# An interaction network on one core: loads of the first chunk reordered, leftover pairs regrouped, gathers spread over 15 tiles

**Profiler page.** The page is one execution under the profiler, slowest core; times in us unless marked ns, Lnnn a source line. Parts: engine busy times, 40 slices in busy tenths (PEclk is TensorE's granted clock), DMA queues, the critical chain, the costliest instruction groups (busy, mean ns, idle before and its releaser), DMA issues.

```text
span 1345.5 us, 21705 instructions
## 1 busy us (share of the span) xinstructions
PE 1266.1 (94%) x5782; PEld 984.9 (73%) x5782; DVE 1027.9 (76%) x3308; ACT 761.2 (57%) x2607; POOL 1091.3 (81%) x1088
## 2 busy tenths in 40 slices
PE   2289899999999999999999999999999999999998
PEld 2257676787768877688767877688776887778787
DVE  4068698778977788777877879777887878977883
ACT  2146565546655566555655566555665556655673
POOL 7658888888888888888888888888888887765573
PEclk9699999999999999999999999999999999999999
DMA  9542231322313142222313223131231314121000
GB/s 268 95 134 57 36 107 41 87 60 32 112 30 84 51 87 72 52 71 36 100 49 87 55 32 109 27 94 52 54 105 23 93 34 99 57 84 57 1 1 1
DMA packets 127371, 91.77 MB, mean 68 GB/s; under 512 B 84120, under 2 KB 89760, under 8 KB 126992
## 3 DMA queue, kind: packets, MB, share of 16 engines
q1 hardware_dynamic: 117012, 87.46, 24.5%
q0 software_dynamic: 9984, 2.58, 2.7%
q10 hardware_dynamic: 252, 0.34, 0.1%
HBM read 86.53 MB, written 3.81 MB: 67 GB/s over the span
## 4 chain that ended last, share of the span: by engine, by line
PE 74%; POOL 14%; DVE 6%; issue 4%; DMA 1%; ACT 1%; SPq 0%; POOLq 0%; DVEq 0%; ACTq 0%
PE y L532 17%; PE y L534 17%; PE y L533 17%; PE l L504 10%; POOL e_land L413 7%; PE tl L557 5%; PE gr L543 4%; POOL psum L430 4%; DVE acc L928 3%; POOL psum L434 2%; POOL total L439 1%; PE tl L578 1%; DVE pairs L879 1%; PE gr L495 1%; DMA x0p<-x_scratch 1%
## 5 line engine op out<-in xcount | busy, mean ns | idle before, releaser
L748 ACT ACTIVATE prods<-y,e_sc 128x128 f32<-128x128 f32 x2048 | 585.6, 376 | 501.0 <-PE y L534 314.5
L928 DVE SCALAR_TENSOR_TENSOR acc<-y,e_sc,acc 128x128 f32<-128x128 f32 x2688 | 738.5, 342 | 163.6 <-PE y L534 161.4
L532 PE MATMUL y<-w1hi,x1hi 128*128 128x512 f32 (+1 forms) x1280 | 582.7, 455 | 18.1 <-DVE acc L928 13.9
L534 PE MATMUL y<-w1hi,x1lo 128*128 128x512 f32 (+1 forms) x1280 | 495.8, 387 | 0.0
L533 PE MATMUL y<-w1lo,x1hi 128*128 128x512 f32 (+1 forms) x1280 | 495.1, 387 | 0.0
L430 POOL TENSOR_TENSOR psum<-psum,prods 128x512 f32<-128x512 f32 x256 | 348.7, 1362 | 97.3 <-ACT prods L748 70.1
L413 POOL DMA_INDIRECT e_land<-in_tbl,ids_sb x312 | 308.2, 988 | 88.6 <-issue 63.5
L532 PEld LDWEIGHTS y<-w1hi,x1hi 128*128 128x128 f32 x1280 | 241.4, 189 | 103.7 <-issue 24.9
L533 PEld LDWEIGHTS y<-w1lo,x1hi 128*128 128x128 f32 x1280 | 241.5, 189 | 69.7 <-issue 28.5
L534 PEld LDWEIGHTS y<-w1hi,x1lo 128*128 128x128 f32 x1280 | 240.3, 188 | 49.4
L504 PE MATMUL l<-pairs,w0t 128*128 128x512 f32 x384 | 196.5, 595 | 0.0
(11 more groups left out here) (94 smaller groups left out, 593.0 us busy)
## 6 DMA issues: line engine op xcount, KB each, us to landing
x0s<-x_scratch SPq DMA_DIRECT2D x160, 256.0 KB, 3.3
x0r<-x_scratch SPq DMA_DIRECT2D x64, 252.0 KB
x0a<-x_scratch SPq DMA_DIRECT2D x32, 256.0 KB, 6.4
x0l<-x_scratch SPq DMA_DIRECT2D x180, 28.0 KB
e_land<-in_tbl,ids_sb POOLq DMA_INDIRECT x312
gram<-in_L_rec_W SPq DMA_DIRECT2D x2, 2496.0 KB, 12.7
x_scratch<-e_land SPq DMA_DIRECT2D x32, 104.0 KB
x0p<-x_scratch SPq DMA_DIRECT2D x32, 78.0 KB
```

The costliest lines, as they stand in the source:

```text
L532: pe.matmul(bank[:, 0:w], lhsT=hi, rhs=w1hi[:, cols], start=True, stop=False)
L534: pe.matmul(bank[:, 0:w], lhsT=lo, rhs=w1hi[:, cols], start=False, stop=True).then_inc(ready, 1)
L748: ins = act.activation(prods[:, e, j * H:(j + 1) * H], bank[:, j * H:(j + 1) * H], ACT.Copy, scale=e_sc[:, q % 2, d, k * JB + j:k * JB + j ...
L928: ins = dve.scalar_tensor_tensor(a, yj, x, a, ALU.mult, ALU.add)
```

**Old kernel.**

- time, median of 3: 1345.09 us
- profiled execution, its time: 1347.33 us
- profiled execution, its span: 1345.5 us
- TensorE matmul busy: 1266.1 us, 94%
- GpSimd busy: 1091.3 us, 81%
- VectorE busy: 1027.9 us, 76%
- ScalarE busy: 761.2 us, 57%

**Reference program.**

```python
e = jnp.stack([tbl_f[ids[:, f]] for f in range(39)], axis=1)   # (1024, 39, 16), as X0
Xi = X0
for W, b in ((W0, b0), (W1, b1), (W2, b2)):                    # H = 128 each
    Xi = jnp.einsum('hjk,bjd,bkd->bhd', W.reshape(H, 39, Fi), X0, Xi) + b[None, :, None]
    res.append(Xi.sum(axis=2))
h = jnp.concatenate([*res, dense_ctx], axis=1)
h = jnp.maximum(h @ W_top1 + b_top1, 0.0)
h = jnp.maximum(h @ W_top2 + b_top2, 0.0)
y = h @ W_top3
```

**Modification.** Three parts. First, x0p(0) is the first load after the stores of batch tile 0, and x0r(0) moves from the sync engine's queue to ScalarE's, ahead of x0l(0). Second, the pairs are divided anew: x0r takes fields 32 to 37 with all 20 shifts (120 rows, before 7 fields with 18 shifts, 126 rows), and the left-over pairs are the 20 of field 38 (before 14 of fields 32 to 38). The left-over rows of a pair of chunks are loaded with 8 DMAs of 120 rows per operand in all, before with 12 DMAs of 84; the sums for W0 take 160 VectorE instructions, before 50. Third, the 39 gathers for a batch tile are done by twos and threes, 18 in tiles 9 to 15 of one batch tile and 21 in tiles 0 to 7 of the one that follows; before, 15 were done in tiles 11 to 15 and 24 in tiles 0 to 7, by threes. Tile 8 has none in the kernel after; tiles 8 to 10 had none before. GpSimd's wait for the stores moves from tile 11 to tile 9 with them.

```diff
-J_REST, S_REST = F - J_WIDE, 18
-S_LEFT = SHIFTS - S_REST
-N_LEFT = J_REST * S_LEFT
-LEFT_AT = (0, 32, 64)
+J_REST = F - 1 - J_WIDE
+N_LEFT = SHIFTS
 LEFT_CHUNKS = 2
+
+LEFT_UP, LEFT_LOW, LEFT_REM = (20, 104), (0, 40), (64, 84)
+
+LEFT_ROWS = (((0, 2), (64, 1)), ((40, 1), (84, 2)))
+LEFT_LOADS = 2 * sum(len(rows) for rows in LEFT_ROWS)
+
+LEFT_LOW_ROWS = (slice(0, 20), slice(32, 64))
 T_FULL = T_WIDE + 1
 T0 = T_FULL + 1
 W0_TILES = T_FULL + LEFT_CHUNKS
-LEFT_LOADS = 2 * LEFT_CHUNKS * len(LEFT_AT)
...
-GATHERS = 3
-EARLY = 5
-EARLY_FIELDS = GATHERS * EARLY
+
+EARLY_AT = {9: 2, 10: 3, 11: 2, 12: 3, 13: 2, 14: 3, 15: 3}
+LATE_AT = {0: 3, 1: 2, 2: 3, 3: 2, 4: 3, 5: 3, 6: 3, 7: 2}
+EARLY_FIELDS = sum(EARLY_AT.values())
...
-    places = [(s // S_WIDE * P + s % S_WIDE, S_WIDE, 0, J_WIDE)]
-    if s < S_REST:
-        places.append((T_WIDE * P + s, S_REST, J_WIDE, J_REST))
-    else:
-        for c in range(LEFT_CHUNKS):
-            for at in LEFT_AT:
-                places.append(((T_FULL + c) * P + at + c * N_LEFT + s - S_REST, S_LEFT, J_WIDE, J_REST))
+    places = [(s // S_WIDE * P + s % S_WIDE, S_WIDE, 0, J_WIDE), (T_WIDE * P + s, SHIFTS, J_WIDE, J_REST)]
+    for c in range(LEFT_CHUNKS):
+        for at in (LEFT_UP[c], LEFT_LOW[c], LEFT_REM[c]):
+            places.append(((T_FULL + c) * P + at + s, 1, F - 1, 1))
     return places
...
-        def left_load(q, n):
-
-            n, c = divmod(n, LEFT_CHUNKS)
-            block, operand = divmod(n, 2)
-            at = LEFT_AT[block] + c * N_LEFT
-            row, step = ((J_WIDE, 0), (J_WIDE + S_REST, ROW))[operand]
-            return x0l[at:at + N_LEFT, operand, :], x0_rows(row, q + c, [ROW, J_REST], [step, S_LEFT])
+        def left_loads(q):
+
+            for c in range(LEFT_CHUNKS):
+                for at, times in LEFT_ROWS[c]:
+                    rows = slice(at, at + times * N_LEFT)
+                    yield x0l[rows, 0, :], x0_rows(F - 1, q + c, [0, times * N_LEFT])
+                    yield x0l[rows, 1, :], x0_rows(F - 1, q + c, [0, times], [ROW, N_LEFT])
...
-                    sp.dma_start(x0r[0:J_REST * S_REST, n, :], x0_rows(J_WIDE, q, [ROW, J_REST], [step, S_REST]))\
+                    sp.dma_start(x0r[0:J_REST * SHIFTS, n, :], x0_rows(J_WIDE, q, [ROW, J_REST], [step, SHIFTS]))\
                         .then_inc(b_loaded[T_WIDE], 16)
...
-                for n in range(LEFT_LOADS):
-                    sp.dma_start(*left_load(q, n)).then_inc(l_loaded, 16)
+                for to, source in left_loads(q):
+                    sp.dma_start(to, source).then_inc(l_loaded, 16)
...
+            load_x0p(0)
             load_x0a(0)
             for t in range(T_WIDE):
                 load_x0s(0, t)
-            load_x0r(0)
-            load_x0p(0)
             load_x0a(1)
             load_x0p(1)
...
-                if u == TPB - EARLY and i + 2 < BT:
+                if u == min(EARLY_AT) and i + 2 < BT:
                     pool.wait_ge(ids_loaded, (i + 3) * 16)
                     pool.wait_ge(e_stored, (i + 2) * STORES)
                 add_banks(n)
-                if u >= TPB - EARLY and i + 2 < BT:
-                    for m in range(GATHERS):
-                        gather((u - TPB + EARLY) * GATHERS + m)
-                if i + 1 < BT:
-                    for f in range(EARLY_FIELDS + u * GATHERS, min(EARLY_FIELDS + (u + 1) * GATHERS, F)):
-                        gather(f)
+                if u in EARLY_AT and i + 2 < BT:
+                    f = sum(m for v, m in EARLY_AT.items() if v < u)
+                    for m in range(EARLY_AT[u]):
+                        gather(f + m)
+                if u in LATE_AT and i + 1 < BT:
+                    f = EARLY_FIELDS + sum(m for v, m in LATE_AT.items() if v < u)
+                    for m in range(LATE_AT[u]):
+                        gather(f + m)
                 finish_tile(n)
...
-            for n in range(LEFT_LOADS):
-                act.dma_start(*left_load(0, n)).then_inc(l_loaded, 16)
+            for n, step in enumerate((0, ROW)):
+                act.dma_start(x0r[0:J_REST * SHIFTS, n, :], x0_rows(J_WIDE, 0, [ROW, J_REST], [step, SHIFTS]))\
+                    .then_inc(b_loaded[T_WIDE], 16)
+            for to, source in left_loads(0):
+                act.dma_start(to, source).then_inc(l_loaded, 16)
...
-            rows = slice(LEFT_AT[1], LEFT_AT[1] + LEFT_CHUNKS * N_LEFT)
-            dve.tensor_tensor(w0l[rows, :, :],
-                              y[1][rows, (T_FULL - 4) * P:(W0_TILES - 4) * P].rearrange("p (t h) -> p t h", h=H),
-                              w0l[rows, :, :].bitcast(F32), ALU.subtract).then_inc(w_lo, 1)
+            for c, rows in enumerate(LEFT_LOW_ROWS):
+                cols = slice((T_FULL - 4 + c) * P, (T_FULL - 3 + c) * P)
+                dve.tensor_tensor(w0l[rows, c, :], y[1][rows, cols], w0l[rows, c, :].bitcast(F32), ALU.subtract)\
+                    .then_inc(w_lo, 1)
...
-                rows = slice(LEFT_AT[2], LEFT_AT[2] + LEFT_CHUNKS * N_LEFT)
+                rows = slice(LEFT_REM[0], LEFT_REM[0] + LEFT_CHUNKS * N_LEFT)
```

More of the change, by code:

```diff
@@ L471, in transpose_weights @@
                         pe.wait_ge(w_hi, 3)
-                        pe.wait_ge(w_lo, 1)
+                        pe.wait_ge(w_lo, LEFT_CHUNKS)
                     elif 2 <= last_use < 2 + NB:
-                        pe.wait_ge(w_lo, last_use)
+                        pe.wait_ge(w_lo, LEFT_CHUNKS + last_use - 1)
                     elif last_use >= 0:
@@ L647, in _ @@
             pe.wait_ge(w_hi, n_tr + 1)
-            pe.wait_ge(w_lo, 1 + NB)
+            pe.wait_ge(w_lo, LEFT_CHUNKS + NB)
             pe.wait_ge(bias_done, 2)
```

**Estimate beforehand.** The prediction took the arrival of x0's plain rows to bound the start, and GpSimd, sharing the pace with TensorE, the steady part: 1345 - 5 (start) - 10 (steady part) = 1330 us, range 1320 to 1340.

**After the run.** About level: a run takes 0.44% more time than it did.

The kernel after takes 1352.04 us (median of 5, 1351.51 to 1353.57), the kernel before 1346.47 us (median of 5 in the same comparison): 1.0044 times as long, with a 95% interval of 1.0032 to 1.0055. It was forecast at 1330 us and is 5.6 us slower than before. The profiled execution took 1352.04 us, its span is 1350.3 us.

What follows compares the result with a forecast made beforehand.

Steps and rivals of the forecast that it cites:

- The step on the start: Layer 0 of the first chunk: x0p issued first, last left-over rows landing near 68 to 70 us, removes 4 to 7, call it 5 us.
- The step on the steady part: GpSimd's gathers by twos between threes: it catches up in the first half, 1.5 us per batch tile, seven times, 10 us.
- The step that held: Start of the kernel: the 110 additional small sums of W0 fall before TensorE's 27.74 us of idle time and disappear in it.
- The strongest way to the other side: GpSimd's wait before tile 9: a store 7 us later stalls it 4 us in six batch tiles, time about 1350 us.

**Why the forecast of 1330 us was wrong.**

**The main cause.** The kernel after is 5.6 us slower chiefly because the regrouped left-over pairs are loaded with two DMAs of 40 rows (80 KB each, the same 20 source rows twice) whose source pattern begins with a repeat of 2. These two are served by two DMA engines each, by the count of packets below, and the left-over rows x0l, the last thing that layer 0 of the first chunk needs, land at 76.1 us. With only these two loads split into four of 20 rows, same bytes and same places, x0l landed by 72.73 us and the kernel took 1347.07 us, 1.0008 times before, in place of 1352.04 us and 1.0044 times. The delay needs the second chunk's loads in flight as well: with these held back until x0l was there, it landed at 72.68 us and the kernel took 1348.03 us. Both remedies together were not tried. The number of engines can be read from ScalarE's queue. It moved 0.98 MB in 480 rows of 2 KB but 556 packets; the 76 others are completions, one for each engine of a load, and 2 x 6 for x0r, 6 x 10 for the even left-over loads and 2 x 2 for the double ones make 76. Split, 592 packets were seen, which is 36 more: 4 x 10 in place of 2 x 2. The other kernels fit the same count: before, 168 rows and 12 loads of 7 engines make the 252 packets seen; the order alone has 420 rows and 14 such loads, which make its 518; and the regrouping in the old order has 240 rows, 6 x 10 and 2 x 2, which make its 304. The Trainium skill, DMA: Bandwidth & Descriptors, section Why a DMA increments its semaphore by 16 and not by 1, says that a DMA runs on the largest number of engines up to 16 that divides the slowest dimension of both sides, and that it takes the lowest-numbered ones; by that rule the counts are 6, 10 and 2, and 7 for the loads before, and the packets seen agree with all of them. Which engines were taken no trace here shows.

**The step on the start.** The forecast was that x0p first removes 4 to 7 us, since the last left-over rows would land at about 68 to 70 us. Half of it was right. Loading x0p first let TensorE begin at 57.44 us instead of 70.40, and the order alone, with the old left-over loads, made the kernel 0.12% faster (1344.83 against 1347.04 us); its first tile ended 2.7 us earlier. What failed is the landing of the left-over rows: I went by their size, 480 KB where 336 KB were, and asked neither how many engines would carry them nor what the new order lets loose beside them. With the loads of the second chunk held back until x0l was there, the DMA engines were 0.28 and 0.16 busy from 68 to 72 us while x0l was still missing; it landed at 72.68. So even without the second chunk's loads the landing was put 3 to 5 us too early, and these loads, most of which before were kept back by the wait of the second chunk's x0p until 71.55 us, add 3.5 us in the kernel after. Holding them back gave 1348.03 us: each of the two remedies is enough to win back most of the loss. A gain of 5 us was forecast for the start; in the traces its first tile ended 3.6 us later.

**The clock.** The late rows cost more than their 2.1 us at the rounding of layer 0 (80.02 against 77.90 us), the step that opens layer 1. TensorE stood idle for 5.12 us, and the stretch from 80 to 84 us has a granted clock of 0.50 (1.2 GHz) where the kernel before has 1.00. From the rounding to the end of the first tile the kernel after takes 19.5 us. The kernel before, the one with the order alone, the one with the regrouping alone and both kernels with only the gathers changed all take 18.0 to 18.1 us, and in all five the clock is 1.00 when layer 1 begins. The three kernels with order and regrouping take 19.5 to 19.6: the kernel after at 0.50, with the second chunk's loads held back at 0.60 and with the double loads split at 0.63. A matmul of 128x512 in layer 1 takes 0.63 us in the low stretch and 0.39 to 0.40 us at 1.00. So about 1.5 us are the price of the clock. Why it held with the order alone and not with the loads split, with nearly equal waits of TensorE before its last products of layer 0 (1.40 and 1.70 us), I have not settled.

**The step on the steady part.** The forecast was 10 us, since twos between threes let GpSimd catch up. That spacing pays was right; its application was wrong, and this is the larger error of the sum: 10 us were to go, and in the traces 1.2 us came on after the first tile. I treated the number of gathers per batch tile as fixed and looked at their spacing only. I also took the 10.36 us of tiles 32 to 39 for the price of their three gathers, at 1.1 us each; but eight tiles at the same place without any gather take 10.5 us each. The change also moves three gathers from tiles 0 to 7 into tiles 9 to 15. Tiles 0 to 7 are held by the tail of the batch tile before on TensorE: without any gather (tiles 112 to 119) eight of them take 83.8 us, with 24 before 82.9, with 21 after 81.3, so there is little to win there. In tiles 8 to 15, where eight tiles without gathers (104 to 111, GpSimd catching up at first) take 65.6 us before, GpSimd sets the pace: 18 gathers take 77.6 us against 75.0 for 15. The ends of tiles 103, 111 and 119 of the kernel before:

```profile
1114.24 0.79 POOL L444 TENSOR_TENSOR x2t<-total 128x128 f32<-128x128 f32 x1
...
1179.82 0.90 POOL L444 TENSOR_TENSOR x2t<-total 128x128 f32<-128x128 f32 x1
...
1263.63 0.92 POOL L444 TENSOR_TENSOR x2t<-total 128x128 f32<-128x128 f32 x1
```

TensorE shows it too. From the end of tile 31 to that of tile 39 its matmuls leave no idle time, before or after; in the eight tiles that follow it idles 2.1 us before and 2.3 us after, and nothing with the gathers spread as 15 and 24. The gathers of the change alone made the kernel 2 us slower (1349.10 us, 1.0018 times before). A spread over the same 15 tiles, but with 15 and 24, took 1331.56 us, 0.9883 times before: 83.6 and 71.1 us for the halves. Spreading is worth 15.5 us here, and putting three gathers into the wrong half takes 17.5. Whether the threes in tiles 10, 12 and 14 or the number in the half matters was not tried apart.

**The step that held.** The forecast let the 110 additional sums of W0 disappear in TensorE's idle time. They delay the weight transposes, which begin at 28.22 us where they began at 20.65:

```profile
28.22 1.94 PE L482 MATMUL y<-ident,x0s 128*128 128x128 f32 x8 [28.22 <-DVE x0s L850]
```

But the bias matmul behind them still starts at 41.4 us against 41.7, and TensorE is idle for 15 us before x0p in the kernel after. No cost of theirs shows.

**The strongest way to the other side, a stall of GpSimd at the stores before tile 9, did not come.** In the kernel after the first load behind the stores goes at 488.31, and GpSimd begins tile 41, which is tile 9 of its batch tile, at 491.62 with no idle time before it. These are two timelines, of the sync engine's queue and of GpSimd:

```profile
488.31 0.56 SPq L301 DMA_DIRECT2D x0a<-x_scratch  x1
```

```profile
491.62 1.73 POOL L431 TENSOR_TENSOR psum<-prods 128x512 f32<-128x512 f32 x1
```

The trace before gave 3.3 us of room between this load and the end of the tile before (485.57 and 488.85); between the load and tile 41 there are still 3.3 us. The kernel was slower, but not for this reason.

**What the parts add up to.** Alone, the order gives 0.12%, the gathers cost 0.18% and the regrouping 0.19%: together 0.25%, where the whole lost 0.44% (0.32 to 0.55). The gain of the order vanishes beside the regrouping, since x0l then ends the start in its place (first tile at 99.56 with both, 99.43 with the regrouping alone); without that gain the parts give 0.37%, which the interval holds. With the double loads split the whole is 0.08% slower than before (-0.01 to 0.17), and the order and the gathers alone add up to 0.06%: what is left for the regrouping then is within the noise.

**What to carry to other kernels.**

Cost a load by the engines that will carry it, not by its bytes: an access pattern that begins with a repeat of 2 put 80 KB on two of sixteen engines here, and the count of small completion packets in the queue's line tells how many served it. When periodic work is spread, first find which stretch of the period each engine limits, and then put the work where its engine has room; evenness within the stretch comes second. A load that comes late may be what keeps the next stage's loads back, so ask what moving it forward releases.

**What was not expected of the hardware.**

Two loads of 80 KB on two engines each, with the second chunk's loads in flight, delayed the landing of a group of loads by 3.4 us (76.13 against 72.73 us when they were split into four). With the regrouping alone another queue's load came late too: x0p, 78 KB on the sync engine's queue, at 73.30 in place of 70.40 us; that the two crowded engines did this is not shown. And TensorE's granted clock was 0.50 in the first stretch of layer 1 after a wait of 5.12 us, where it had already been 1.00 from 68 to 72 us.
